# State-0 products on ScalarE, carried state through v's first column, expert weights split one stage earlier by way of DRAM

**Profiler page.** How to read it: one execution, slowest core, us unless ns; L and a number is a source line. 1 busy time by engine, 2 the same in 40 slices (tenths; PEclk the granted TensorE clock), 3 DMA queues, 4 the chain that set the end, 5 groups by cost and what they waited for, 6 DMA issues and landing times. The chain is left out here.

```text
span 4198.2 us, 48613 instructions
## 1 busy us (share of the span) xinstructions
PE 3836.2 (91%) x15575; PEld 2300.2 (55%) x15575; DVE 3485.8 (83%) x4627; ACT 2588.7 (62%) x4102; POOL 2585.2 (62%) x1314
## 2 busy tenths in 40 slices
PE   6679898989998989989898989899979979999999
PEld 4344545455444544544544455445544468888887
DVE  5899999999999999999999999999999155555555
ACT  4667676767677776767676767676755233343433
POOL 3778787777878787878787878778876120000000
PEclk8779999999999999999999999999989989999999
DMA  5122222222222222222222222222222511111110
GB/s 179 43 70 66 89 67 85 73 83 78 84 68 88 69 89 88 70 92 66 88 66 89 67 85 80 82 72 88 64 83 74 202 56 53 40 40 40 40 40 36
DMA packets 147748, 317.90 MB, mean 76 GB/s; under 512 B 15388, under 2 KB 15772, under 8 KB 147012
## 3 DMA queue, kind: packets, MB, share of 16 engines
q1 hardware_dynamic: 139936, 281.74, 20.7%
q0 software_dynamic: 6832, 28.99, 1.9%
q10 hardware_dynamic: 756, 4.44, 0.3%
HBM read 289.36 MB, written 25.76 MB: 75 GB/s over the span
## 5 line engine op out<-in xcount | busy, mean ns | idle before, releaser
L575 POOL TENSOR_TENSOR vv<-big,bb 128x1536 f32<-128x1536 f32 x512 | 1767.4, 3453 | 595.1 <-DVE hh L615 579.8
L586 ACT ACTIVATE bank<-big,a_neg 128x512 f32<-128x512 f32 x1536 | 1045.3, 689 | 795.4 <-DVE hh L615 791.2
L675 PEld LDWEIGHTS bank<-ident,hh 128*128 128x128 f32 x6144 | 758.6, 146 | 1092.1 <-DVE yy L661 508.1
L675 PE MATMUL bank<-ident,hh 128*128 128x128 f32 x6144 | 1026.6, 289 | 258.0 <-DVE yy L661 161.9
L661 DVE SCALAR_TENSOR_TENSOR yy<-bank,ct,yy 128x384 f32<-128x384 f32 x1760 | 1036.1, 601 | 135.5 <-PE bank L675 131.8
L615 DVE TENSOR_TENSOR_SCAN hh<-bank,hl,vv 128x512 f32<-128x512 f32 x768 | 972.2, 1273 | 25.5 <-ACT bank L586 14.5
L615 DVE TENSOR_TENSOR_SCAN hh<-bank,vv 128x512 f32<-128x512 f32 x768 | 926.3, 1214 | 37.5 <-POOL vv L575 19.1
L795 PE MATMUL bank<-tt,wring 128*128 128x512 f32 x1152 | 556.4, 596 | 17.1 <-ACT tt L781 16.3
L826 PE MATMUL bank<-hid,wring 128*128 128x512 f32 x1152 | 553.0, 596 | 1.8 <-DVE xr L842 1.8
L1745 POOL DMA_DIRECT2D out<-xb x16 | 12.2, 765 | 777.3 <-DVE xb L1740 777.3
L1696 ACT ACTIVATE big<-bank,vv 128x512 f32<-128x512 f32 x180 | 123.9, 688 | 366.7 <-PE bank L1601 366.7
(11 more groups left out here) (179 smaller groups left out, 5027.1 us busy)
## 6 DMA issues: line engine op xcount, KB each, us to landing
bb<-b_rows SPq DMA_DIRECT2D x512, 256.0 KB, 3.3
wring<-in_w_m SPq DMA_DIRECT2D x192, 384.0 KB, 3.1
xn<-in_x SPq DMA_DIRECT2D x16, 768.0 KB, 4.7
xr<-in_x SPq DMA_DIRECT2D x16, 768.0 KB, 6.1
x_scratch<-xr SPq DMA_DIRECT2D x16, 768.0 KB, 5.1
xb<-x_scratch SPq DMA_DIRECT2D x16, 768.0 KB, 4.5
out<-xb POOLq DMA_DIRECT2D x16, 768.0 KB, 4.0
big<-in_x SPq DMA_DIRECT2D x14, 768.0 KB, 5.5
```

What stands on the lines that cost most here:

```text
L575: e_v.inc_by(eng.tensor_tensor(vv[:, k % 2, :, :], wu[:, G3 * g:G3 * g + G3, :], bb[:, k % NBB:k % NBB + 1, :].to_broadcast([P, G3, T]), A ...
L586: e_da.inc_by(eng.activation(da[t % NDA][:, :], dt[:, j, :], ACT.Exp, scale=a_neg[:, j, n:n + 1]))
L675: ins = eng.transpose(ht[c % NHT][:, i * P:(i + 1) * P], hh[:, k % 2, i, c * P:(c + 1) * P], ident[:, :])
```

**Timings so far.**

| what | us |
|---|---|
| median of 3 runs (4197.45 to 4197.76) | 4197.73 |
| the profiled execution, its own time | 4199.85 |
| its span, first to last instruction | 4198.2 |
| TensorE busy (matmul) | 3836.2 (91%) |
| VectorE busy | 3485.8 (83%) |
| ScalarE busy | 2588.7 (62%) |
| GpSimd busy | 2585.2 (62%) |
| layer 0 with the units' scans | 0 to 3254.7 |
| last dense step | 3254.7 to 3372.5 |
| layer 1 | 3372.5 to 4198.2 |

**Reference program.**

```python
# layer 0, on the group-normed x; L = 1024 positions, 768 inner channels, 16 states
t = layernorm(x); xm, z = split(t @ in_proj)
xc = silu(conv3(xm)); dt, B, C = split(xc @ x_proj); dt = softplus(dt @ dt_proj + b)
for l in range(L):                               # per channel and state
    h = exp(dt[l] * A) * h + dt[l] * xc[l] * B[l]
    y[l] = sum over states (h * C[l]) + xc[l] * D
x = x + mlp((y * silu(z)) @ out_proj)
# layer 1
top2 = top_k(softmax(groupnorm(x) @ gate_w + gate_b), 2)
x = x + sum over experts (coef_e * (relu(x_n @ w1_e + b1_e) @ w2_e + b2_e))
```

**Patch.** It has four parts.

1. **State 0.** The eight products of state 0 in each unit (`INITS`, slots 0 and 16, four chunks) go from VectorE (L659) to ScalarE (`init_act`), in the slot after, between the exponentials: chunks 0 and 1 before the first, chunk 2 before the second, chunk 3 before the third. TensorE waits for them where it reuses the `ht` bank.
2. **Carried state.** Every scan starts from 0.0. In odd units the carried state goes in through v: once per group GpSimd forms A*dt of position 0 (`carried_log`, 128x48), ScalarE takes its exp (`carried_act`), GpSimd multiplies `hl` with it (`carried_state`), and after each of the 32 products of L575 GpSimd waits for its own product and adds a 128x3 column into the first column of v; only this add releases the scan.
3. **Places.** A new `ORDER` and new `LAGS`; `SPREAD_LAG` 5 for 3, `BURST_QUOTA` 8 for 3; the spread states are 1, 2, 6, 11, 13 in place of 1, 6, 9, 11, 13. `PE_A` and `PE_B` of 4 and 8 twelfths are the thirds used before.
4. **Expert weights.** They are loaded and split during the last dense step: ScalarE forms eight high parts from slot 10 of that step on (`expert_high`), each after the one two before has been subtracted and stored; GpSimd, between its loads for the gate, issues the store of the high part, subtracts, and issues the store of the rest (`expert_low`). They go to DRAM (`we_d`, 9.4 MB in 16 stores). Layer 1 loads them from there (`load_weights`, 16 loads on SyncE's queue), between the loads of x, and no longer splits anything.

The diff, cut to its core:

```diff
+PE_A = 4
+PE_B = 8
...
-ORDER = ("Y3 Y4 Y5 pad:3:0:3 DT3 pad:5:0:10 DT4 GN0 pad:5:19:6 O0 O1 DT5 O2 MU0 M1.0 pad:1:0:0 "
-         "M1.1 pad:1:7:3 M1.2 M1.3 VAR0 M1.4 M1.5 pad:0:8:4 XM0 XM1 pad:2:2:3 XM2 pad:3:2:1 M2.0 "
-         "XM3 M2.1 pad:0:11:1 XM4 XM5 M2.2 Z0 XP0 Z1 Z2 M1.6 M1.7 M1.8 M1.9 M1.10 M1.11 "
-         "pad:3:13:1 Y0 Y1 pad:3:3:0 M2.3 DT0 M2.4 DT1 pad:0:4:0 DT2 Y2 pad:0:8:0 M2.5 Z3 Z4 Z5 "
-         "CT0")
...
-LAGS = {"Y.dve": 1, "Y.pool": 1, "Z.act": 0, "O.act": 0, "M1.act": 0, "M2.dve": 1, "MU.dve": 1,
-        "MU.act": 2, "VAR.act": 0, "VAR.pool": 5, "XM.act": 0, "XM.pool": 2, "XM.act2": 2,
-        "XP.act": 7, "XP.sync": 1, "CT.dve": 8, "DT.act": 1, "DT.pool": 5, "GN.act": 3,
...
-        "Z5.act": 6, "DT1.pool": 6, "M17.act": 2, "Y2.pool": 8, "M14.act": 8, "M11.act": 4,
-        "DT2.pool": 7, "Y5.pool": 2, "XM3.pool": 3, "XM1.act2": 3, "DT3.act": 2}
...
+ORDER = ("pad:3:1:0 Y3 Y4 Y5 pad:5:0:14 DT3 GN0 pad:5:19:6 O0 DT4 O1 DT5 O2 MU0 M1.0 pad:1:7:5 "
+         "M1.1 M1.2 M1.3 pad:1:0:0 VAR0 M1.4 M1.5 pad:2:6:2 XM0 pad:0:6:2 XM1 XM2 M2.0 pad:0:10:2 "
+         "pad:3:4:3 XM3 M2.1 XM4 XM5 M2.2 Z0 XP0 Z1 Z2 M1.6 M1.7 M1.8 M1.9 M1.10 pad:3:13:0 Y0 "
+         "M1.11 pad:0:3:1 Y1 pad:3:3:0 M2.3 DT0 M2.4 DT1 Y2 M2.5 DT2 pad:0:5:1 Z3 Z4 CT0 Z5")
...
+LAGS = {"Y.dve": 1, "Y.pool": 1, "Z.act": 1, "O.act": 4, "M1.act": 0, "M2.dve": 1, "MU.dve": 1,
+        "MU.act": 1, "VAR.act": 1, "VAR.pool": 4, "XM.act": 0, "XM.pool": 2, "XM.act2": 2,
+        "XP.act": 11, "XP.sync": 1, "CT.dve": 6, "DT.act": 0, "DT.pool": 5, "GN.act": 2,
...
+        "Y4.pool": 3, "Z5.act": 5, "DT1.pool": 6, "M17.act": 9, "Y2.pool": 5, "M21.dve": 2,
+        "DT5.pool": 1, "DT1.act": 1, "M110.act": 2, "M14.act": 9, "Z3.act": 2, "M11.act": 7,
+        "DT2.pool": 7, "Y5.pool": 4, "Z0.act": 5, "XM1.act2": 1, "XM4.pool": 3, "DT3.act": 1,
...
+SPLIT_FROM = 10
 DENSE_SLOTS = 31
-SPREAD_LAG = 3
+SPREAD_LAG = 5
...
-BURST_QUOTA = 3
-SPREAD_MASK = 10818
+BURST_QUOTA = 8
+SPREAD_MASK = 10310
...
-MACS = [(k, c) for k in range(SLOTS) for c in range(CH) if not spread(k, c)]
+INITS = [(k, c) for k in range(0, SLOTS, NS) for c in range(CH)]
+MACS = [(k, c) for k in range(SLOTS) for c in range(CH) if k % NS and not spread(k, c)]
...
+        we_d = nc.dram_tensor("expert_parts", (2 * E, 2, P, KC * C), F32).ap()
...
-            e_v.inc_by(eng.tensor_tensor(
-                vv[:, k % 2, :, :], wu[:, G3 * g:G3 * g + G3, :],
-                bb[:, k % NBB:k % NBB + 1, :].to_broadcast([P, G3, T]), ALU.mult))
+            js = slice(G3 * g, G3 * g + G3)
+            product = eng.tensor_tensor(
+                vv[:, k % 2, :, :], wu[:, js, :],
+                bb[:, k % NBB:k % NBB + 1, :].to_broadcast([P, G3, T]), ALU.mult)
+            if not u.half:
+                e_v.inc_by(product)
+                return
+            e_vp.inc_by(product)
+            if k == 0:
+                carried_state(eng, u, 0)
+            eng.wait_ge(s_h0, u.b * NG + g + 1)
+            eng.wait_ge(e_vp.sem, u.b * SLOTS + k + 1)
+            first = vv[:, k % 2, :, 0]
+            e_v.inc_by(eng.tensor_tensor(first, first, hl[:, n, js], ALU.add))
+
+        def carried_log(eng, u, g):
+
+            js = slice(G3 * g, G3 * g + G3)
+            e_dt.wait(eng, u, G3 * g + G3 - 1)
+            eng.tensor_tensor(h0[:, :, :], a_neg[:, js, :],
+                              dt[:, js, 0:1].to_broadcast([P, G3, NS]), ALU.mult).then_inc(s_h0m, 1)
+
+        def carried_state(eng, u, g):
+
+            js = slice(G3 * g, G3 * g + G3)
+            eng.wait_ge(s_hl, u.b * SLOTS + NS * (g + 1))
+            eng.wait_ge(s_h0e, u.b * NG + g + 1)
+            part = hl[:, :, js]
+            eng.tensor_tensor(part, part, h0[:, :, :].rearrange("p j n -> p n j"),
+                              ALU.mult).then_inc(s_h0, 1)
+
+        def carried_act(eng, u, g):
+
+            eng.wait_ge(s_h0m, u.b * NG + g + 1)
+            eng.activation(h0[:, :, :], h0[:, :, :], ACT.Exp).then_inc(s_h0e, 1)
...
-                if u.half:
-                    wait_last(eng, u, SLOTS - 1 if k >= 2 else max(k, SLOTS - 2 + k))
-                elif k >= 2:
+                if u.half and k < 2:
+                    wait_last(eng, u, SLOTS - 2 + k)
+                elif not u.half and k >= 2:
                     wait_last(eng, u, k - 2)
             e_da.wait(eng, u, G3 * k + i)
-            start = hl[:, n, j:j + 1] if u.half else 0.0
             e_scan.inc_by(eng.tensor_tensor_scan(
                 hh[:, k % 2, i, :], da[(G3 * k + i) % NDA][:, :], vv[:, k % 2, i, :],
-                start, ALU.mult, ALU.add))
+                0.0, ALU.mult, ALU.add))
...
-            if n == 0 and c == 0:
+            earlier = max(m for m in INITS + MACS if m < (k, c) and m[1] == c)
+            if earlier in INITS:
+                e_in.wait(eng, u, INITS.index(earlier))
+            else:
+                e_mac.wait(eng, u, MACS.index(earlier))
+            e_ht.wait(eng, u, CH * k + c)
+            y = y_part(g, c)
+            e_mac.inc_by(eng.scalar_tensor_tensor(
+                out=y, in0=ht[c % NHT][:, 0:G3 * P], scalar=ct[:, u.half, c, n:n + 1], in1=y,
+                op0=ALU.mult, op1=ALU.add))
+
+        def init_act(eng, u, k, c):
+
+            g, n = scan_of(k)
+            if c == 0:
                 e_cc.wait(eng, u)
                 e_yt.wait(eng, u, G3 * g + G3 - 1, back=1)
-            if n:
-                e_mac.wait(eng, u, MACS.index(max(m for m in MACS if m < (k, c) and m[1] == c)))
             e_ht.wait(eng, u, CH * k + c)
-            y = y_part(g, c)
-            scale = ct[:, u.half, c, n:n + 1]
-            if n == 0:
-                ins = eng.tensor_scalar(y, ht[c % NHT][:, 0:G3 * P], scale, None, ALU.mult)
-            else:
-                ins = eng.scalar_tensor_tensor(out=y, in0=ht[c % NHT][:, 0:G3 * P], scalar=scale,
-                                               in1=y, op0=ALU.mult, op1=ALU.add)
-            e_mac.inc_by(ins)
+            e_in.inc_by(eng.activation(y_part(g, c), ht[c % NHT][:, 0:G3 * P], ACT.Copy,
+                                       scale=ct[:, u.half, c, n:n + 1]))
...
+            if last in INITS:
+                e_in.wait(eng, u, INITS.index(last), back=back)
...
+        def gate_load(eng, loads):
+
+            if 0 in loads:
+                e_zp.wait(eng, Unit(NB - 1, 1))
+                e_op.wait(eng, Unit(NB - 1, 0))
+                e_st.wait(eng, Unit(EARLY - 1, 1))
+            for n in loads:
...
+        e_hi = [hh[:, i, :, :].rearrange("p k t -> p (k t)")[:, 0:KC * C] for i in range(2)]
+        e_lo = [wide(bb), wide(sp)]
+
+        def expert_high(q):
+            def act(eng):
+                if q == 0:
+                    e_ht.wait(eng, Unit(NB - 1, 1))
+                if q % E == 0:
+                    eng.wait_ge(s_eraw[q // E], 16)
+                if q >= 2:
+                    eng.wait_ge(s_est[q % 2], 16 * (q // 2))
+                    eng.wait_ge(s_elo, q - 1)
+                eng.activation(e_hi[q % 2].bitcast(F32R), e_raw[q], ACT.Copy).then_inc(s_ehi, 1)
+            return act
+
+        def expert_low(eng, q):
+            eng.wait_ge(s_ehi, q + 1)
+            eng.dma_start(we_d[q, 0], e_hi[q % 2]).then_inc(s_est[q % 2], 16)
+            if q >= 2:
+                eng.wait_ge(s_est[2 + q % 2], 16 * (q // 2))
+            eng.tensor_tensor(e_lo[q % 2].bitcast(F32R), e_raw[q], e_hi[q % 2],
+                              ALU.subtract).then_inc(s_elo, 1)
+            eng.wait_ge(s_elo, q + 1)
+            eng.dma_start(we_d[q, 1], e_lo[q % 2]).then_inc(s_est[2 + q % 2], 16)
...
+            if n == NU and name == "act":
+                for q in range(2 * E):
+                    at[SPLIT_FROM + q].append(expert_high(q))
...
+                    if scan.half and k == 0:
+                        carried_log(eng, scan, 0)
                     scan_pool(eng, scan, k)
+                    if scan.half and k == NS - 4:
+                        carried_log(eng, scan, 1)
+                    if scan.half and k == NS - 2:
+                        carried_state(eng, scan, 1)
                 if name == "pool" and scan and 0 <= k - SPREAD_LAG < SLOTS \
                         and spread(k - SPREAD_LAG, CH - 1):
                     spread_pool(eng, scan, k - SPREAD_LAG, CH - 1)
+                if name == "act" and live and scan.half and k == NS - 3:
+                    carried_act(eng, scan, 1)
                 if name == "act" and live:
                     for t in range(G3 * k + NDA if k else 0, G3 * (k + 1) + NDA):
+                        if (k - 1) % NS == 0 and t >= G3 * k + NDA:
+                            for c in ((0, 1), (2,), (3,))[t - G3 * k - NDA]:
+                                init_act(eng, scan, k - 1, c)
                         if t == G3 * (k + 1) + NDA - 1 and k >= 1 and spread(k - 1, CH - 1):
                             spread_act(eng, scan, k - 1, CH - 1)
                         if t < SLOTS * G3:
```

(43 more changed lines are left out.)

49 lines of the change are left out of this document (22 added, 27 removed), and 8 rows, old and new, of the table LAGS.

**Outcome.** The edit saved 0.73% of the run time.

The changed kernel takes 4168.2 us (median of 4, 4167.8 to 4169.2) against 4197.7 us (4197.5 to 4203.5): a ratio of 0.9927, interval 0.991 to 0.9944. It is faster by 29.6 us, where 62 were forecast. The profiled execution takes 4167.82 us, its span is 4166.2, and 32.0 us of span went away.

The account below looks back on a forecast made before the run. VectorE was taken to bound from a unit's end to slot 2 of the next, TensorE slots 3 to 30. Terms: -43 - 21 + 4 + 10 - 7 - 3 + 4 - 6 = -62 us, so 4136 us; 8-in-10 range 4096 to 4178.

Parts of the forecast that it names:

- the likeliest case: Whole kernel: the forecast itself, 62 us faster, 4136 us, own range 4110 to 4160; given a chance of 0.58.
- rival B: Slot 1: no gain because ScalarE's chain becomes the late one, and the boundary costs more; -30 us, 4168 us; chance 0.13.
- State 0 as a whole: Products moved off VectorE: 34 us from 14 middle units, 5 from unit 15, 4 from unit 0; -43 us, bounds -20 and -74.
- State 0, slot 1: Slot 1 of each unit: VectorE has no idle time there, so four products of 0.597 us less save 2.4 us.
- State 0, slot 17: Slot 17: inside the stretch TensorE fills, so moving four products counts 0; 2.4 us more if VectorE bound it.
- Scans from 0.0: Odd units: scans 59 ns shorter each; 2.1 us in seven units, 5.7 in unit 15; -21 us, bounds -15 and -45.
- The carried state: Odd units: GpSimd's adds cost 0.5 us a unit, +4 us; the later first scan costs 1.3 us each, +10 us.
- The places: Even units lose their 1.06 us first-scan wait for GpSimd, -7 us; one state sum less in slots 1 to 3, -3 us.
- The last dense step: Expert parts in ScalarE's queue make TensorE wait for GELUs and the logits copy; +4 us, bounds 0 and +20.
- Layer 1: Start of layer 1: with no GpSimd splitting, three VectorE products take 0.18 us each; -6 us, bounds -7 and +5.
- Rival C: Unit starts: TensorE is the bound there too, through its low clock, so losses meet the gains; 4191 to 4205 us; chance 0.07.
- little is gained in the middle: Slots 3 to 30: TensorE, busy 166.3 of 173.2 us, fills them, so time taken from VectorE is worth little.

Follow-up runs that it names:

- Part 2 alone: Only the scans from 0.0 with the carried state through v, on the kernel before, second group's carried step one slot later: 4195.8 us, ratio 0.9992.
- without part 1: The changed kernel with the products of state 0 left on VectorE, all else of the change kept: 4188.1 us, ratio 0.9971.
- part 1 alone: Only the eight products of state 0 moved to ScalarE, on the kernel before with its old places: 4190.9 us, ratio 0.9981.
- the transposes: The changed kernel with 12 idle 128x128 transposes more on TensorE in slots 1 and 2 of each unit: 4168.0 us, ratio 0.993; also tried on later versions.

**Why the prediction was half right and half wrong.**

It named the sign, and its range of 4096 to 4178 holds 4168.2; but the gain of 62 us was twice what came, and 4168.2 lies outside the likeliest case's own range of 4110 to 4160. It is the time of rival B, by accident: B had slot 1 stay near 6 us with ScalarE late, and slot 1 fell to 4.7 us. Of the signs, odd units came out near what was said (195.35 us for 196.5), even ones did not (197.1 for 193). By its own terms, in span:

- **State 0 as a whole (-43): the first step that failed.** Beside the other parts it is worth 20 us in the medians, and 24 up to the last scan of the two traces (3239.6 to 3215.6): 3.2 us for 4.8 in a pair of middle units, 1.4 for 5 in unit 15, 0.65 for 4 in unit 0. VectorE does not bind unit 15 nearly alone: 7.3 us less work for it shortened that unit by 4.8.
- **State 0, slot 1 (-2.4 a unit): right.** 2.22 and 2.08 us in the trace.
- **State 0, slot 17 (0): wrong.** It costs 0.5 to 0.65 us a unit, 8 us in all. I looked at what VectorE saves, not at what ScalarE has to do there; its rows stood in the trace, but I had ScalarE only as a mean of 55 idle us.
- **Scans from 0.0 (-2.1 an odd unit): right in the number, by luck.** A unit's length has the wait at its end, not at its start, so the same rows should have given 2.8 + 0.7 = 3.5. Part 2 alone shows 2.1, of which 1.6 lie in slots 3 to 30.
- **The carried state (+0.5 and +1.3): right in the start, 1.35 us.** Behind the start the scans of the changed kernel wait for the column 0.8 us an odd unit; what of it lengthens the unit was not measured. What I took as given, the exponential's place behind the others, is worth more than the term: moved ahead it gains 22.8 us.
- **The places (-7 and -3): right in the sum, wrong in the items.** They are worth 10.5 us beside the others. The wait in slot 31 went (1.3 us ahead of even units). The missing state sum in slots 1 to 3 shows nowhere; slots 3 and 4 got more to do, and slots 5 to 16 less.
- **The last dense step (+4): the second step that failed. The mechanism was right, the size was off.** It is +14.9. I let the third part wait for issues and a subtraction; it waits for a store to land, which took 8 us among the loads. I counted the issue and not the landing. TensorE's two waits there are 12.2 us.
- **Layer 1 (-6): right**, 7.8. The products after the group sum, which the earlier trace rows has at 1.80 and 2.53 us:

```profile
3352.97 0.17 DVE L335 TENSOR_TENSOR vv<-vv 128x3 f32<-128x3 f32 x1
3353.17 0.17 DVE L337 TENSOR_TENSOR vv<-vv 128x3 f32<-128x3 f32 x1
...
3353.37 0.17 DVE L339 TENSOR_TENSOR vv<-vv 128x3 f32<-128x3 f32 x1
```

  With GpSimd idle they take 0.17 us. The Trainium skill (SBUF — State Buffer, "SBUF: two separate sides") has a VectorE instruction with two SBUF inputs and a GpSimd instruction that reads SBUF exclude one another; the trace agrees. The loads of the weights were in time too; the stretch in which they run moves 405 GB/s (its row has the columns of the earlier trace rows). The Trainium skill (HBM Reference, "Specifications") has the 358 GB/s that I had set against the trace as the share of a core when both cores of a pair stream, and about 425 for a core that streams alone. This kernel runs on one core, and its 401 and 405 GB/s agree with that.

```profile
3350.00:3380.00 30.00, 27.27 (x155) 23.39 (x156) 14.92 (x55) 8.90 (x15) 0.00 (x0) 0.76 1.02 405
```


**Where the 30 us are.** By parts: state 0 is 19 us short (24 for 43), the last dense step 11, parts 2 and 3 together 2 (without part 1 the last scan ends at 3239.6 for 3254.7, so 15 us for -21 + 4 + 10 - 7 - 3 = -17), and layer 1 gives 2 more. By slots: a pair of units was to lose 2 x 2.4 + 2.1 - 0.5 - 1.3 + 1.06 + 0.4 = 6.6 us and lost 3.65. Of the 2.9 us between, the low clock in slots 3 and 4 is (1.95 + 1.26) / 2 = 1.6, slots 17 to 30 are 1.15 (as with part 1 alone), slot 1 is 0.5, and 0.35 went the other way. Over seven pairs that is 20 of the 21 us that the units fell short (39.1 = 1.1 ahead of the first scan + 3.9 in unit 0 + 7 x 3.65 + 8.5 in unit 15).

**The steps that failed** are two. The first is the sentence that a microsecond taken from VectorE up to slot 2 is worth a microsecond, together with the 0 for slot 17. The unit gives part of it back later. Alone, part 1 takes 2.1 us from slot 1 and leaves a unit 0.2 to 0.3 us shorter, since slots 3 and 4 then run in part at the low clock and slots 17 to 30 pay for ScalarE's copies. Beside the other parts it leaves 1.6 us of 2.4. The second is the +4 of the last dense step, which measured +14.9.

The sum had no term for the low clock in slots 3 and 4, which costs 11 us of the changed kernel's time. Rival C had the clock, but as the bound at the starts. That it is the clock is shown by units of one kernel with the same work (13.7 us against 12.0), by those of part 1 alone (195.1 us in unit 2, 196.5 in unit 8) and by the transposes, in even units of the traces. That part 1 brought it there is shown only where part 1 stands alone; beside the other parts a pair has 2.85 us of it without part 1 and 3.21 with it. Why it falls into one unit and not into the next stays open, and so do the shortfalls of units 0 and 15 and why clearing the even units' slots moved the median of no kernel.

**What is right by accident:** the sentence that little is gained in the middle. I put it down to TensorE; less work for TensorE gained 0.5 us of 2.8.

**What to carry to other kernels.**

When two engines are both over 90% busy, take a microsecond from each in turn and measure; neither may be the bound (0.17 and 0.28 us came of it here). Try a part of a change alone and also leave it out of the whole: part 1 was worth 8 us the one way and 20 the other, and only the second showed that the low clock did not hang on it. Before a small step is put into an engine's queue, look at what stands ahead of it there: 0.2 us of exponential behind 4.4 us of table loads and SiLUs made the first scan of the odd units wait 2.3 us. A wait for a store counts from issue to landing under the traffic of that stage (8 us here), and in an in-order queue what stands behind it pays (TensorE waited 8.7 us).

**What the hardware showed that I had not expected.**

- Shortening a slot in which TensorE idles can move its low clock into a slot where it is full: from 0 to 2.93 us a unit with part 1 alone. The same work of slots 3 and 4 took 12.0 us at 1.00 and 13.7 at 0.88 in odd units, and 12.1 at 1.00 and 15.1 at 0.79 in even ones.
- The effects of parts of a change on the clock do not add: the parts gave 0.5 and 0.2 us a pair alone and 2.9 together, and the difference lies in slots 3 and 4.
- A higher mean granted clock need not be a shorter time: 0.963 to 0.966 with the idle transposes, 0.961 to 0.962 without, both at 4168 us.
- A store of 576 KB took 8.6 us to land in the median of the eight high parts (274 GB/s moved in the 35 us around the first of them), and 3.9 us is the row of the 768 KB stores of the output in the quiet layer 1:

```profile
3255.00:3290.00 35.00, 22.80 (x157) 10.74 (x156) 1.02 (x6) 14.75 (x19) 22.62 (x20) 0.80 0.82 274
```

```profile
out<-xb POOLq DMA_DIRECT2D x16, 768.0 KB, 3.9
```
